# Attention order at the last two projections, constants on another queue, and the encoder's next x high parts made in the last tile

### What is the reference?

```python
def enc(W1, b1, g, be, W2, b2):                       # once for er, once for ei
    h = gelu(_ln(x @ W1.T + b1, g, be))               # 1024 x 2048 by 2048 x 2048
    return (h @ W2.T + b2).reshape(B, 4, 512)         # again 2048 x 2048
sr, si = enc(er_...), enc(ei_...)
qr, qi, kr, ki, vr, vi = projections of sr or si, 512 x 512 each, in 8 heads of 64
ar = qr kr + qi ki ; ai = qi kr - qr ki               # over the 4 tokens of a row
w = softmax(sqrt(ar ** 2 + ai ** 2 + 1e-8) / 8)
out_r, out_i = w vr, w vi
...                                                   # output projections, mixing, measurement,
y = relu(relu([z, r_x] @ W_top1 + b_top1) @ W_top2 + b_top2) @ W_top3
```

### What was edited?

In the encoder ScalarE's loop over the two halves is written out. In the last two tiles of the first half, now outside the loop, ScalarE makes the next half's x high parts, four after each chunk of the very last tile, and only then brings that tile to SBUF; each waits for the matmuls of its chunk instead of for those of the whole half. In the attention stage the four constants are loaded from ScalarE's queue, ahead of its first copy, instead of from SyncE's between and behind the first loads; TensorE waits for them at the first transposes instead of at its start. In each block the order at the sixth and seventh projection (counted from 0) changes on TensorE, ScalarE and VectorE.

```diff
@@ encoder, ScalarE
-                if not isinstance(tile, int):
+                if not isinstance(tile, int) or tile > 0:
                     act.wait_ge(w_used, 1 + (tile - 1) * CHUNKS + ch + 1)
...
-            with act.Fori(0, HALVES) as h:
-                for k in range(FT):
-
-                    act.wait_ge(x_in[k // CK], 16 * (h + 1))
-                    act.wait_ge(w_used, 1 + h * HC)
-                    nc.scalar.copy(x_hi[:, k, :], pre_i[:, k, :]).then_inc(x_hi_made, 1)
+            def high_of_x(h, k):
+                act.wait_ge(x_in[k // CK], 16 * (h + 1))
+                if h:
+                    act.wait_ge(w_used, 1 + h * HC - CHUNKS + k // CK + 1)
+                nc.scalar.copy(x_hi[:, k, :], pre_i[:, k, :]).then_inc(x_hi_made, 1)
+
+            for k in range(FT):
+                high_of_x(0, k)
+            for h in range(HALVES):
...
+                        peeled = g == L2_I and part == 1 and h + 1 < HALVES
-                        with act.Fori(part * IT // 2, (part + 1) * IT // 2) as it:
+                        with act.Fori(part * IT // 2, (part + 1) * IT // 2 - peeled) as it:
...
+                        if peeled:
+                            for f in (FT - 2, FT - 1):
+                                for ch in range(CHUNKS):
+                                    high_of_chunk(h * HT + START[g] + f + 1, ch)
+                                    if f == FT - 1:
+                                        for k in range(ch * CK, (ch + 1) * CK):
+                                            high_of_x(h + 1, k)
+                                tile_to_sbuf(h, g, f, f % 2)
@@ attention, SyncE
-            sp.dma_start(bqk[:], b_qk).then_inc(consts_in, 16)
...
-            sp.dma_start(bv[:], b_v).then_inc(consts_in, 16)
-            sp.dma_start(mask[:], mask_dram).then_inc(consts_in, 16)
-            sp.dma_start(ident[:], ident_dram).then_inc(consts_in, 16)
@@ attention, ScalarE
-                    if not begins and i in (5, 7):
-                        for h in range(i - 5, i - 3):
+                    if not begins and i in (6, 7):
+                        for h in range(2 * i - 12, 2 * i - 10):
                             attended_out(k - 1, p_before * HPP, h)
...
+            act.dma_start(bqk[:], b_qk).then_inc(consts_in, 16)
+            act.dma_start(bv[:], b_v).then_inc(consts_in, 16)
+            act.dma_start(mask[:], mask_dram).then_inc(consts_in, 16)
+            act.dma_start(ident[:], ident_dram).then_inc(consts_in, 16)
             high_of_w(0)
@@ attention, VectorE
+                low_of_qk(k, 6)
+                turn_ki(k, 1)
                 masked(k, 0, (0, 1))
-                low_of_qk(k, 6)
+                low_of_qk(k, 7)
                 masked(k, 0, (2, 3))
-                turn_ki(k, 1)
-                low_of_qk(k, 7)
                 reduce(k, 0)
@@ attention, TensorE
-            pe.wait_ge(consts_in, 64)
-
...
+                if isinstance(k, int) and nth == 0:
+                    pe.wait_ge(consts_in, 64)
                 pe.wait_ge(wbd_made, nth + 1)
...
+                project(k, 6)
                 if not begins:
                     attend(k - 1, 0)
                     attend(k - 1, 1)
-                project(k, 6)
+                project(k, 7)
                 scores(k, 0)
-                project(k, 7)
                 if not begins:
                     attend(k - 1, 2)
                     attend(k - 1, 3)
                 scores(k, 1)
```

### Where does the old version spend its time?

How to read it: one execution, slowest core, us unless ns; L and a number is a source line. 1 busy time by engine, 2 the same in 40 slices (tenths; PEclk the granted TensorE clock), 3 DMA queues, 4 the chain that set the end, 5 groups by cost and what they waited for, 6 DMA issues and landing times. The chain is left out here.

```text
span 3313.0 us, 44846 instructions
## 1 busy us (share of the span) xinstructions
PE 3024.7 (91%) x14416; PEld 2493.9 (75%) x14416; DVE 1460.4 (44%) x1694; ACT 1467.1 (44%) x2295; POOL 1372.7 (41%) x1010
## 2 busy tenths in 40 slices
PE   8999999999999999997999999999699999257876
PEld 6888888887888888885888888888587778045555
DVE  1014433001004433003666666566435443699993
ACT  3223636323223636324655655655433342435542
POOL 4444544444444444442322441331632210477661
PEclk9999999999999999998999999999899999678888
DMA  4333333532333333334222332221522311311000
GB/s 150 95 109 95 98 115 118 172 121 92 96 109 97 96 112 117 123 121 138 64 64 63 76 78 63 70 65 30 158 85 83 115 58 45 131 51 58 29 32 7
DMA packets 224815, 297.88 MB, mean 90 GB/s; under 512 B 19152, under 2 KB 121936, under 8 KB 222544
## 3 DMA queue, kind: packets, MB, share of 16 engines
q1 hardware_dynamic: 208720, 260.89, 26.0%
q10 hardware_dynamic: 14976, 35.66, 2.8%
q0 software_dynamic: 1024, 0.07, 0.1%
HBM read 244.11 MB, written 52.43 MB: 90 GB/s over the span
## 5 line engine op out<-in xcount | busy, mean ns | idle before, releaser
L45 POOL TENSOR_TENSOR w_lo<-w_raw,w_hi 128x512 fp32r<-128x512 f32 x548 | 715.2, 1308 | 803.4 <-ACT w_hi L181 803.3
L181 ACT CAST w_hi<-w_raw 128x512 fp32r<-128x512 f32 x548 | 339.6, 623 | 852.7 <-PE enc_mm L40 834.6
L38 PE MATMUL enc_mm<-x_hi,w_hi 128*128 128x512 f32 x1664 | 651.3, 391 | 22.3 <-DVE x_lo L45 21.4
L39 PE MATMUL enc_mm<-x_lo,w_hi 128*128 128x512 f32 x1664 | 649.0, 390 | 0.0
L40 PE MATMUL enc_mm<-x_hi,w_lo 128*128 128x512 f32 x1664 | 648.9, 390 | 0.0
L38 PEld LDWEIGHTS enc_mm<-x_hi,w_hi 128*128 128x128 f32 x1664 | 313.5, 188 | 89.2 <-DVE x_lo L45 21.8
L45 POOL TENSOR_TENSOR s_lo<-s_raw,s_hi 128x512 fp32r<-128x512 f32 x128 | 161.2, 1293 | 510.5 <-ACT s_hi L525 510.5
L39 PEld LDWEIGHTS enc_mm<-x_lo,w_hi 128*128 128x128 f32 x1664 | 313.5, 188 | 65.9 <-issue 1.0
L40 PEld LDWEIGHTS enc_mm<-x_hi,w_lo 128*128 128x128 f32 x1664 | 313.4, 188 | 65.2
L38 PE MATMUL proj_ps<-s_hi,wq_hi 128*128 128x512 f32 x512 | 207.7, 406 | 18.4 <-DMA att_ident<-ident 18.4
L40 PE MATMUL proj_ps<-s_hi,wq_lo 128*128 128x512 f32 x512 | 201.2, 393 | 0.0
(11 more groups left out here) (215 smaller groups left out, 6245.6 us busy)
## 6 DMA issues: line engine op xcount, KB each, us to landing
w_raw<-w_enc SPq DMA_DIRECT2D x548, 256.0 KB, 2.6
s_raw<-s_both SPq DMA_DIRECT2D x128, 256.0 KB, 3.7
s_both<-s_out ACTq DMA_DIRECT2D x64, 256.0 KB, 2.2
attended<-o_sb SPq DMA_DIRECT2D x128, 128.0 KB, 2.6
o_raw<-attended SPq DMA_DIRECT2D x64, 256.0 KB, 3.3
mixed<-ri_out ACTq DMA_DIRECT2D x32, 512.0 KB, 2.6
states<-mixed SPq DMA_DIRECT2D x8, 2048.0 KB, 8.0
pre_i<-xT SPq DMA_DIRECT2D x8, 1024.0 KB, 10.4
```

The source lines that it names most:

```text
L38: nc.tensor.matmul(out, w_hi, x_hi, start=start, stop=False, **more)
L39: nc.tensor.matmul(out, w_hi, x_lo, start=False, stop=False, **more)
L45: return engine.tensor_tensor(lo, full, hi.bitcast(F32), ALU.subtract)
L181: nc.scalar.copy(w_hi[:, ch], w_raw[:, ch]).then_inc(w_hi_made, 1)
```

### How long did it take before?

| | before |
|---|---|
| median of three runs | 3318.06 us (3316.53 to 3319.74) |
| profiled execution, its own time | 3315.15 us |
| its span | 3313.0 us |
| TensorE busy (PE) | 3024.7 us, 91% of the span |
| VectorE busy (DVE) | 1460.4 us, 44% |
| ScalarE busy (ACT) | 1467.1 us, 44% |
| GpSimd busy (POOL) | 1372.7 us, 41% |
| granted TensorE clock, mean | 0.96 |

### Faster or slower?

The kernel now needs 1.1% less time.

| | before | after |
|---|---|---|
| median | 3317.97 us (4 runs, 3316.53 to 3319.74) | 3280.18 us (4 runs, 3279.60 to 3282.04) |
| ratio | | 0.9887, 95% interval 0.9870 to 0.9904 |
| profiled execution, its own time; its span | 3315.15; 3313.0 us | 3282.04; 3280.2 us |
| TensorE busy | 3024.7 us | 3014.8 us |
| granted TensorE clock, mean | 0.96 | 0.96 |

What follows compares the result with a forecast made beforehand. TensorE, busy 91% of the span, was taken to bound the kernel in both changed stages. Terms of 7 + 6 + 20 = 33 us off 3318 led to a predicted 3286 us, range 3272 to 3304.

Steps and rivals of the forecast that it cites:

- The block: Attention block: scores' wait for q's low part vanishes, about 0.6 us a block of masking wait stays; some 20 us off.
- The strongest way to a slower time: Attention block: VectorE's new order and ScalarE's close outputs hold scores 1.5 us more per block; 3329 us; slower: chance 0.05.
- The turn of the halves: Encoder, between halves: x high parts made behind the last tile's chunks shorten TensorE's 7.6 us wait for x_lo; 7 us off.
- The start of the attention: Attention start: without the 18.4 us identity wait, the first three projections run during loading; about 6 us off, an estimate.
- the fourth projection's bank: Attention start: fourth projection needs a bank freed only after ScalarE has gone through all eight state pieces, limiting the gain.

### Why was the prediction right, and where its sizes were off?

The main cause of the 37.8 us is the new order in the attention block. Between the first and the last transposes the fifteen blocks went from 733.4 to 715.6 us, 17.8 us less, and a kernel with the new order alone shows the same 715.6 and ran at 3296.0 us against 3317.6. The turn of the encoder's halves gave 10.3 us by the traces (755.4 to 745.2), and the earlier start of the attention about 4. The forecast was 3286 us, from terms of 20, 7 and 6 us (their sum, 33, gives 3285); the measured time is 3280.18. The signs and the order of the three terms held. That their sum comes so near to the 32 us found for the same three parts is luck in part, since one term was too high, one too low and one too high again.

**The block (20 us forecast, 17.8 measured).** The step was that the second scores' wait for q's low part vanishes, with the seventh projection moved ahead of the first scores, and that the wait for the masking stays in part. That is what the trace shows. VectorE in one block before, and after (start us, length; in brackets the idle time before and what ended it):

```profile
1710.23 1.41 DVE L730 TENSOR_TENSOR prod<-s_ps,att_mask 128x512 f32<-128x512 f32 x2 [2.14 <-PE s_ps L40]
1711.66 1.52 DVE L698 SCALAR_TENSOR_TENSOR kk<-proj_ps,bqk,kk 64x512 fp32r<-64x512 f32 x2
1713.21 1.29 DVE L730 TENSOR_TENSOR prod<-s_ps,att_mask 128x512 f32<-128x512 f32 x2
1714.54 1.22 DVE L707 TENSOR_SCALAR kk<-kk 64x2048 fp32r<-64x2048 f32 x1
1716.86 1.52 DVE L698 SCALAR_TENSOR_TENSOR qs<-proj_ps,bqk,qs 64x512 fp32r<-64x512 f32 x2 [1.10 <-ACT qs L538]
1718.41 2.29 DVE L737 TENSOR_REDUCE arai<-prod 128x64 f32<-128x2048 f32 x1
```

```profile
1734.67 1.52 DVE L710 SCALAR_TENSOR_TENSOR kk<-proj_ps,bqk,kk 64x512 fp32r<-64x512 f32 x2
1736.22 1.22 DVE L719 TENSOR_SCALAR kk<-kk 64x2048 fp32r<-64x2048 f32 x1
1739.39 1.41 DVE L742 TENSOR_TENSOR prod<-s_ps,att_mask 128x512 f32<-128x512 f32 x2 [1.94 <-PE s_ps L40]
1740.83 1.52 DVE L710 SCALAR_TENSOR_TENSOR qs<-proj_ps,bqk,qs 64x512 fp32r<-64x512 f32 x2
1742.38 1.29 DVE L742 TENSOR_TENSOR prod<-s_ps,att_mask 128x512 f32<-128x512 f32 x2
1743.70 2.29 DVE L749 TENSOR_REDUCE arai<-prod 128x64 f32<-128x2048 f32 x1
```

Before, q's low part ended at 1716.86 + 1.52 = 1718.38, where TensorE had ended its products with v at about 1718.0; after, it ended at 1742.35, and TensorE came for it at 1744.29. The reduction, behind which the masking of the second scores stands, now starts 0.59 us ahead of those scores instead of 0.30, so that the wait for the masking fell only from about 1.16 to 0.93 us. The forecast left 0.6 there and counted sixteen blocks, which makes 22 us and not 20; in the first one, where there is no earlier block's work to put between, the waits went only from 3.41 + 3.02 = 6.43 us to 5.94.

The waits alone are less than the gain: in the fifteen later blocks they fell from 25.3 to 13.9 us, 11.4 of the 17.8. The forecast priced a wait by its length, and a wait costs more. TensorE around its only wait in a block, after:

```profile
1889.35 0.28 PE L40 MATMUL s_ps<-kk,qs 128*128 128x256 f32 x1
1890.56 0.39 PE L38 MATMUL s_ps<-kk,qs 128*128 128x256 f32 x1 [0.93 <-DVE prod L742]
1890.78 0.28 PE L39 MATMUL s_ps<-kk,qs 128*128 128x256 f32 x1
```

Matmuls of this size otherwise start 0.12 us apart. Here two steps take 1890.78 - 1889.35 = 1.43 us instead of 0.24, so the wait of 0.93 us costs 1.19. A block at full clock went from 49.04 us with 1.83 us of waits to 47.90 with 0.93; with VectorE's order put back, which brings the second wait back, it took 50.69 with 3.51, again 47.2 us besides its two waits against 47.0 besides the one. The remaining 3 us or so are two blocks that ran at a clock of 0.97 before; after, all fifteen show 1.00.

The forecast gave TensorE's order the credit. It is one of two halves: with VectorE's old order under the new TensorE order the kernel took 3337.3 us, and with VectorE's new order under the old TensorE order 3439.1. ScalarE's two outputs went with TensorE's order in all of these runs, so that their share is not shown. The strongest way to a slower time, VectorE's order holding up the scores, was thus real; it does not come about because TensorE's new order gives VectorE the time for it.

**The turn of the halves (7 us forecast, 10.3 measured).** The mechanism held: behind the last matmul of the first half TensorE now waits 0.2 us instead of 7.67 (0.5 in two other kernels with the same encoder). Mis-sized was what the wait costs beyond itself. The stretch behind the wait before (the window, its length, TensorE's busy time; the number before the two DMA columns is the granted clock):

```profile
769.65:781.50 11.85, 11.85 (x41) 9.60 (x42) 9.46 (x16) 8.79 (x17) 3.78 (x3) 0.76 0.05 11
```

and the same place after:

```profile
760.00:771.00 11.00, 10.97 (x49) 8.78 (x48) 10.46 (x11) 6.17 (x11) 5.67 (x5) 1.00 0.38 121
```

Behind the idle stretch the clock was at its lower level, 1.2 GHz: thirteen matmuls follow each other at 0.41 to 0.59 us, most of them at 0.427, instead of 0.228, which makes 2.7 us more. In another execution with the same encoder and the same wait (the kernel with the new block order alone) it was 1.6 us. The forecast counted 7 of the 7.67 us alone. The Trainium skill, "TensorE: Matmul & The Clock Gate", Part 1, says that the array runs at half its clock when the engine has been idle; the traces agree, with 0.76 granted behind the wait and 1.00 without it. The forecast also priced the wait as that for the copies and low parts. With the loop written out and the copies still late the wait was 3.38 us, so over half of it was ScalarE's way back to the top of its loop, 3.2 us with no instruction shown, and a table load of 1.28 us.

**The start of the attention (6 us forecast, about 4 measured).** The step that failed is the fourth projection's bank: it was to hold TensorE until ScalarE had gone through all the state pieces. The trace shows no wait there; the first three projections started at 1518.38, about twelve of their matmuls at the lower clock, and the fourth followed at 1528.97 without a gap. ScalarE had ended the eighth state piece at 1524.51 and turned to the first bank at once, and VectorE had read it by 1527.4, 1.5 us before TensorE came for it. What sets the start is the first state's low part on GpSimd (12.1 us of wait; it starts at 1516.97, once the piece has landed and been copied), and the stage does begin 5.6 us earlier than with the constants put back; but 1.7 us more of waits in the first block take part of it back, and the kernel with the constants put back ran 4.2 us slower than the changed one. With a clock in that block of 0.85 to 0.92 from kernel to kernel, this is good to 2 or 3 us. The two halves of this step, the other queue and the later wait, were put back together, so that neither is shown by itself.

These three sum to about 32 us. The rest, 5 to 6 us, is not put down to a part of the change: executions of one kernel lie 2 to 12 us apart, and the medians differ by 4.7 us more than the two profiled executions do. By medians alone the new order is worth 21.6 us, the early x high parts 5.9 and the constants 4.2; that would leave about 6 for the loop written out, which was not run by itself.

### What carries over to other kernels?

When two in-order engines hand work to each other several times in a block, their orders are one choice: list, for each hand-over, when it is ready and when it is wanted, and move both programs together; here either half alone cost 57 and 159 us against both, and the two together won 18. When a wait between two stages is priced, add what it costs beyond its length (0.26 us for one of 0.93 at full clock here) and the time at the lower clock behind it (1.6 to 2.7 us behind one of 7.7), and look at what the releasing engine did in the wait: a return to the top of a long loop can be the larger part. A start that is moved up is worth what arrives by then, not the wait that is removed: 18.4 us of wait became 4 us of time.

### What did the runs show of the hardware that was not expected?

- ScalarE's return to the top of its outer loop cost 3.2 us in which no instruction ran; with the loop written out and the copies still late the same place took 0.2 us (763.41 to 763.63). The Trainium skill, "Runtime: NRT & Kernel Launch", Instruction fetch mechanics, says that a taken branch to a target outside the fetched window waits for a fetch; the gap agrees with that, but no run here shows the fetch itself.
- At the top of that loop stood a table load of 1.28 us in front of a plain copy, at the start of the kernel (11.07) and at the turn (766.96), and none in front of that copy where the loop was written out.
- Small waits that repeat came with a lower clock: with VectorE's new order alone 6.7 us of waits in a block came with a granted clock of 0.91 and a block of 58.0 us, while in the changed kernel one wait of 0.93 us a block came with 1.00 throughout the fifteen later blocks, at 47.9 us each.
